# Row maxima of a stacked attention: split on GpSimd, scores three batches ahead, part copies issued in another order

### Which function is being tuned?

```python
q = _split_heads(query @ wq.T + bq, B)
k = _split_heads(value @ wk.T + bk, B)
v = _split_heads(value @ wv.T + bv, B)
scores = jnp.einsum('bhqd,bhkd->bhqk', q, k) / scale
attn = jax.nn.softmax(scores, axis=-1)
ctx = jnp.einsum('bhqk,bhkd->bhqd', attn, v)
...
x = x + _L1_xattn_ref(_layernorm(x, axis=-1), ctx_1024, L1_xattn_wq, ...)
x = x + _L2_xattn_ref(_layernorm(x, axis=-1), ctx_1024, L2_xattn_WQ, ...)
x = x + _L3_attn_ref(_layernorm(x, axis=-1), L3_attn_Wq, ...)
x = x + _L3_xattn_ref(_layernorm(x, axis=-1), ctx_1024, ctx_1024, L3_xattn_Wq, ...)
```

### Which lines change?

All of it lies in the shared attention routine. GpSimd instead of VectorE splits the row maxima; the maxima have two buffers (`stack_max`). The scores run three batches ahead instead of two, and the maxima are turned two batches ahead instead of one; the first batches are written out ahead of the loop. ScalarE makes only the high part of the first half of the queries (and of the keys); VectorE makes the other high, mid and low parts. Both queues issue the part copies in the order half 0, then half 1, and the copies of the self attention's keys are cut into halves as well. `direct = 0` means that all batches' maxima go into the stack by DMA; the branches of the code for `b < direct` (products with a table `peak_rows`) are never taken. The parts are laid out in a `peak_parts` of 128 columns, of which 48 are used.

```diff
+            direct = 0
+
+            def placed(b):
+
+                return 32 * (len(range(direct + (direct + b) % 2, B, 2)) * n + (b - direct) // 2 + 1)
...
-                return 7 - b % 2 if grouped else 7
+                return 6 + b % 2 if grouped and b != 2 else 7
...
-            def stack_keys_of(queue, m, t):
-
-                if m == 2:
+            def stack_keys_of(queue, m, h, t):
+
+                if m == 0:
+                    queue.wait_ge(act_done, A.after("khigh"))
+                elif m == 1:
+                    queue.wait_ge(vec_done, V.after("kmid"))
+                else:
                     queue.wait_ge(pool_done, G.after("klow"))
-                else:
-                    queue.wait_ge(act_done, A.after(("khigh", "kmid")[m]))
                 for term in range(TERMS):
                     if KEY_PARTS[term] == m:
                         rows = slice(TILE * t + term, TILE * t + stack_rows, TERMS)
-                        queue.dma_start(key_stack[rows], key_parts[TILE * t:TILE * t + TILE, m]).then_inc(
-                            keys_stacked, 16)
+                        queue.dma_start(key_stack[rows, :, HB * h:HB * h + HB],
+                                        half(key_parts[TILE * t:TILE * t + TILE, m], h)).then_inc(
+                            keys_stacked_second if h else keys_stacked, 16)
...
+            def stack_copies(queue, t):
+
+                for h in range(2):
+                    for m in range(PARTS):
+                        stack_queries_of(queue, m, h, t)
+                        if not early:
+                            stack_keys_of(queue, m, h, t)
...
-                    for m in range(PARTS):
-                        stack_queries(m, 0)
-                    if not early:
-                        for m in range(PARTS):
-                            stack_keys(m)
-                    for m in range(PARTS):
-                        stack_queries(m, 1)
+                    stack_copies(sync, 0)
...
-                        if not early and 2 <= b:
-                            stack_ahead(sync, "L3", ahead_copies[2 * b - 4:2 * b - 2])
+                        if not early:
+                            at = 12 * (b - direct) // (B - direct)
+                            stack_ahead(sync, "L3", ahead_copies[at:12 * (b + 1 - direct) // (B - direct)])
...
-                    for b in range(B):
+                    turned(0, 0)
+                    scores(2, 0)
+                    turn_peaks(1)
+                    turned(0, 1)
+                    scores(2, 1)
+                    weigh(0, 0)
+                    scores(3, 0)
+                    scores(3, 1)
+                    for b in range(1, B):
                         turned(b, 0)
-                        if b + 1 < B:
-                            turn_peaks(b + 1)
+                        if b == 1:
+                            turn_peaks(2)
+                        if b + 3 < B:
+                            scores(b + 3, 0)
+                        weigh(b - 1, 1)
                         if b + 2 < B:
-                            scores(b + 2, 0)
-                        if b:
-                            weigh(b - 1, 1)
+                            turn_peaks(b + 2)
                         turned(b, 1)
-                        if b + 2 < B:
-                            scores(b + 2, 1)
-                        if b and not grouped:
+                        if b + 3 < B:
+                            scores(b + 3, 1)
+                        if not grouped:
...
-                    for h in range(2):
-                        act.wait_ge(pe_done, P.after(f"q{h}"))
-                        part(act, half(query_parts[:, 0], h), by_batch(6 + h), q_b).then_inc(
-                            act_done, A.step(f"qhigh{h}"))
-                    for h in range(2):
-                        act.wait_ge(vec_done, V.after(f"qrest{h}"))
-                        act.copy(half(query_parts[:, 1], h), half(query_rest, h)).then_inc(
-                            act_done, A.step(f"qmid{h}"))
-                    for m in range(PARTS):
-                        stack_queries_of(act, m, 0, 1)
+                    act.wait_ge(pe_done, P.after("q0"))
+                    part(act, half(query_parts[:, 0], 0), by_batch(6), q_b).then_inc(act_done, A.step("qhigh0"))
                     if not early:
-                        high_keys()
-                        stack_keys_of(act, 0, 1)
-                        mid_keys()
-                        stack_keys_of(act, 1, 1)
-                        stack_keys_of(act, 2, 1)
-                    for m in range(PARTS):
-                        stack_queries_of(act, m, 1, 1)
+                        act.wait_ge(pe_done, P.after("k"))
+                        part(act, key_parts[:, 0], by_batch(4, 2), k_b).then_inc(act_done, A.step("khigh"))
+                    stack_copies(act, 1)
...
-                        if b + 1 < B:
+                        if b < 2:
                             take_peaks(b + 1)
+                        if b and b + 2 < B:
+                            take_peaks(b + 2)
                         if b and not grouped:
...
+                    def peak_parts_of(m):
+                        return peak_parts[:].rearrange("p (t c) -> p t c", t=2)[:, :, HH * m:HH * m + HH]
+
+                    def split(b):
+
+                        high, mid, low = (peak_parts_of(j) for j in range(PARTS))
+                        whole, left = (x.rearrange("p (t q) -> p t q", t=2) for x in (stack_max[:, b % 2], row_rest[:]))
+                        at = 3 * (done + b)
+                        pool.wait_ge(half_max, 2 * (done + b) + 2)
+                        if done + b:
+                            pool.wait_ge(peaks_turned, done + b)
+                        pool.tensor_copy(high, whole).then_inc(part_made, 1)
+                        pool.wait_ge(part_made, at + 1)
+                        pool.tensor_tensor(left, whole, high, ALU.subtract).then_inc(part_made, 1)
+                        pool.wait_ge(part_made, at + 2)
+                        pool.tensor_copy(mid, left).then_inc(part_made, 1)
+                        pool.wait_ge(part_made, at + 3)
+                        pool.tensor_tensor(low, left, mid, ALU.subtract).then_inc(peaks_split, 1)
+
+                    for b in range(B):
+                        split(b)
...
+                    def query_parts_steps(h):
+                        high, mid, low = (half(query_parts[:, m], h) for m in range(PARTS))
+                        left = half(query_rest, h)
+                        if h:
+                            vec.wait_ge(pe_done, P.after("q1"))
+                            if q_b is None:
+                                ins = vec.tensor_copy(high, by_batch(6 + h))
+                            else:
+                                ins = vec.tensor_scalar(high, by_batch(6 + h), q_b, None, ALU.add)
+                            ins.then_inc(vec_done, V.step("qhigh1"))
+                            vec.wait_ge(vec_done, V.after("qhigh1"))
+                        else:
+                            vec.wait_ge(act_done, A.after("qhigh0"))
+                        rest(vec, left, by_batch(6 + h), q_b, high).then_inc(vec_done, V.step(f"qrest{h}"))
+                        vec.wait_ge(vec_done, V.after(f"qrest{h}"))
+                        vec.tensor_copy(mid, left).then_inc(vec_done, V.step(f"qmid{h}"))
+                        vec.wait_ge(vec_done, V.after(f"qmid{h}"))
+                        vec.tensor_tensor(low, left, mid, ALU.subtract).then_inc(vec_done, V.step(f"qlow{h}"))
...
-                        out = row_max[:].rearrange("p (t q) -> p t q", t=2)[:, :, HB * h:HB * h + HB]
+                        if done + b >= 2:
+                            vec.wait_ge(peaks_split, done + b - 1)
+                        out = stack_max[:, b % 2].rearrange("p (t q) -> p t q", t=2)[:, :, HB * h:HB * h + HB]
                         vec.tensor_reduce(out, psum[:, 2 * h:2 * h + 2, :].rearrange("p t (i k) -> p t i k", k=T), AXIS_X,
...
-                    def split(b):
-
-                        high, mid, low = (peak_parts[:].rearrange("p (t m q) -> p t m q", t=2, m=PARTS)[:, :, j]
-                                          for j in range(PARTS))
-                        whole, left = (x[:].rearrange("p (t q) -> p t q", t=2) for x in (row_max, row_rest))
-                        at = 3 * (done + b)
-                        vec.wait_ge(half_max, 2 * (done + b) + 2)
-                        if done + b:
-                            vec.wait_ge(peaks_turned, done + b)
-                        vec.tensor_copy(high, whole).then_inc(part_made, 1)
-                        vec.wait_ge(part_made, at + 1)
-                        vec.tensor_tensor(left, whole, high, ALU.subtract).then_inc(part_made, 1)
-                        vec.wait_ge(part_made, at + 2)
-                        vec.tensor_copy(mid, left).then_inc(part_made, 1)
```

(127 more changed lines are left out.)

7 lines of the change are left out of this document (1 added, 6 removed).

### Where does the old version spend its time?

One profiled execution on the slowest core, in us unless ns is written; L12 is line 12 of the kernel. 1 busy time (PEld: TensorE's weight loads), 2 busy tenths in 40 slices (PEclk: granted clock), 3 DMA queues, 4 the chain that ended last, 5 costly groups with the idle time before them and its releaser, 6 DMA issues. The chain is left out here.

```text
span 870.6 us, 13152 instructions
## 1 busy us (share of the span) xinstructions
PE 551.5 (63%) x5101; PEld 305.2 (35%) x5110; DVE 549.7 (63%) x1173; ACT 342.1 (39%) x556; POOL 165.4 (19%) x121
## 2 busy tenths in 40 slices
PE   5999963773671437447545446489976587467654
PEld 2365541442321314323333224243343243323322
DVE  4798954776587458687000358557765587468667
ACT  3156643545465224354232324433322234223435
POOL 2894430000107100013000000005641200300010
PEclk9799975555695556756555557679987577758755
DMA  9300112000002020002000020000002211110000
GB/s 373 159 1 1 37 42 74 4 4 0 0 3 74 1 74 4 3 0 69 11 2 2 11 65 4 2 1 0 1 0 82 74 39 40 34 41 4 3 1 24
DMA packets 20156, 29.63 MB, mean 34 GB/s; under 512 B 3774, under 2 KB 15614, under 8 KB 19454
## 3 DMA queue, kind: packets, MB, share of 16 engines
q1 hardware_dynamic: 15342, 24.08, 8.1%
q10 hardware_dynamic: 4752, 4.72, 1.7%
HBM read 11.56 MB, written 0.52 MB: 14 GB/s over the span
## 5 line engine op out<-in xcount | busy, mean ns | idle before, releaser
L862 DVE TENSOR_REDUCE row_max<-psum 128x8 f32<-128x1024 f32 x80 | 96.4, 1218 | 58.4 <-PE psum L612 57.8
L748 ACT ACTIVATE probsT<-psum 128x1024 f32<-128x1024 f32 x64 | 65.6, 1024 | 81.3 <-PE psum L642 80.8
L338 POOL TENSOR_TENSOR residual<-residual,weights_L 128x1024 f32<-128x1024 f32 x7 | 15.0, 2147 | 270.5 <-DVE normed L309 186.2
L642 PE MATMUL psum<-scratch 51*128 51x128 bf16 x640 | 42.9, 275 | 33.7 <-DMA scratch<-peaksT 30.2
L612 PE MATMUL psum<-scratch 48*128 48x128 bf16 x640 | 43.8, 281 | 30.5 <-DMA scratch<-scratch 26.3
L2258 PE MATMUL psum<-normedT_padded,weights_L 128*128 128x512 f32 x128 | 62.3, 631 | 0.0
L2073 PE MATMUL psum<-scratch,weights_L 128*32 128x8 f32 x1016 | 37.5, 211 | 37.1 <-ACT scratch L2115 37.1
L327 PE MATMUL psum<-weights_C,normed 128*128 128x128 f32 x80 | 20.4, 421 | 47.3 <-DVE normed L309 47.3
L2041 DVE TENSOR_TENSOR residual<-residual,psum 128x1024 f32<-128x1024 f32 x1 | 1.2, 1220 | 76.1 <-PE psum L2086 76.1
L612 PEld LDWEIGHTS psum<-scratch 48*128 48x128 bf16 x640 | 27.2, 122 | 59.7 <-issue 52.0
L642 PEld LDWEIGHTS psum<-scratch 51*128 51x128 bf16 x640 | 24.5, 116 | 60.7 <-DMA scratch<-peaksT 42.1
(11 more groups left out here) (360 smaller groups left out, 1227.2 us busy)
## 6 DMA issues: line engine op xcount, KB each, us to landing
scratch<-scratch SPq DMA_DIRECT2D x34, 128.0 KB
scratch<-scratch SPq DMA_DIRECT2D x60, 64.0 KB
scratch<-scratch ACTq DMA_DIRECT2D x60, 64.0 KB
weights_L<-in_L SPq DMA_DIRECT2D x1, 3160.0 KB, 19.1
weights_L<-in_L SPq DMA_DIRECT2D x1, 2561.0 KB, 24.7
weights_L<-in_L SPq DMA_DIRECT2D x1, 1958.0 KB, 13.1
weights_L<-in_L SPq DMA_DIRECT2D x1, 1476.0 KB, 6.9
scratch<-ternary_L SPq DMA_DIRECT2D x10, 128.0 KB
```

The source lines that it names most:

```text
L642: last = pe.matmul(by_batch(4 + t)[:, i], tile_of(key_stack, t, HB * h + i, b, stack_rows + PARTS), tile_of(query_stack, t, HB * h + i, b, ...
L748: act.activation(flat(probsT[:, heads]), banks(4, 2) if bias is None else flat(biased_scores[:, heads]), ACT.Exp, scale=scale if bias is N ...
L862: vec.tensor_reduce(out, psum[:, 2 * h:2 * h + 2, :].rearrange("p t (i k) -> p t i k", k=T), AXIS_X, ALU.max).then_inc(half_max, 1)
```

### How long did it take before?

| | |
|---|---|
| time, median of 3 runs | 873.42 us (872.66 to 874.88) |
| profiled execution's own time | 872.53 us |
| its span in the trace | 870.6 us |
| mean granted TensorE clock | 0.699 of full speed |
| TensorE matmul busy | 551.5 us (63%) |
| VectorE busy | 549.7 us (63%) |
| ScalarE busy | 342.1 us (39%) |
| GpSimd busy | 165.4 us (19%) |

### Did it help?

New time over old: 0.9578, so faster.

The changed kernel takes 835.7 us (median of 4 runs, 835.42 to 838.62) against 873.04 us before on the same chip (4 runs): ratio 0.9578, 95% interval 0.9551 to 0.9606. The forecast was 849 us, between 834 and 866, so the time lies inside the range, near its fast end. The profiled span fell from 870.6 to 833.4 us, by 37.2.

The account below looks back on a forecast made before the run. The prediction took copy issue to bound each start and alternating VectorE and TensorE work the loop, with TensorE the limit afterwards. Starts 6 plus loops 20, less a discount of 2, took 24 us off 873.4: 849 us, range 834 to 866.

Parts of the forecast that it names:

- VectorE loses 0.8 us a batch: Batch loop: without the four small splits of the maxima and their gaps, about 0.8 us per batch leaves VectorE.
- Turning two batches ahead hides the DMA: Batch loop: turning earlier hides the DMA of the maxima, for which TensorE waited 30.2 us over all 40 batches.
- VectorE's relief and the hidden DMA overlap and count 0.5 us a batch: Batch loop: the two gains overlap, TensorE then being the limit; 0.5 us for each of 40 batches, 20 us.
- The start, 6 us for 1.5 in each of four cross attentions: Attention starts: ScalarE issues copies about 2 us earlier; net 1.5 us in four cross attentions, 6 us, self attention nothing.
- The 0.5 us that GpSimd's split was to give back: Attention starts: GpSimd's split costs some 0.5 us, an estimate, against the about 2 us from earlier copies.
- The discount of 2 us for the longer written-out beginning: Batches written out ahead of the loop: their greater length takes 2 us off the 26 us gain.
- The way to the other side: Loop: small GpSimd operations cost nearly 1.18 us, four take 5.5 us a batch, ending near 897 us; slower given 0.07.

### Why was the prediction right in its direction and small in size?

**The measured outcome and its main cause.** The forecast was 24 us off 873, to 849; the kernel took 835.7, 4.2% less, inside the range given. Of the 37.2 us of span, 29.0 came out of the loops over the batches (in each attention, from the first turned product to the last group of them). There each batch, 4.9 us long on average in the middle of layer 1's loop, was held by two circles of nearly the same length (a circle is a chain of waits that leads from a batch back to the same place in the next). One ran through TensorE's queue: the maxima were turned one batch after their scores, so scores, maximum, split and turning followed each other in every batch (5.2 us in layer 1 with GpSimd's split; 4.3 to 4.5 by way of the DMA of the maxima once the split was cut to one operation). The other was VectorE's own work, 4.47 us with the split. The new order removes the first, GpSimd's split shortens the second to 3.62. Beside a kernel with the new start alone (loops 199.3 us), the split on GpSimd alone left the loops at 200.7, the order alone at 192.1, and both together at 174.2. So of the 25.1 us the order gives 7.2 alone, the split by itself nothing clear of scatter (-1.4), and 19.3 come only from the two together. These sums are of one traced execution each.

**VectorE loses 0.8 us a batch: right in size, wrong as a gain by itself.** In layer 1 VectorE's batch shrank from 4.47 to 3.62 us, by 0.85. In the old order that was worth nothing in sum: GpSimd's four operations take 1.06 us where VectorE's took 0.80, and the split's length stood on TensorE's path. With three of its four operations left out, in the old order, the loops fell by 18.0 us, to 182.7. In layer 3's self attention the split alone even cost 5.9 us of loop (44.7 to 50.6; the kernel before had 47.3): there GpSimd's four operations took 1.9 to 2.8 us in most batches. Its cross attention gained 4.2.

**Turning two batches ahead hides the DMA: right, but the DMA wasn't all that it hides.** TensorE's wait for it ahead of the turned products fell from 30.2 to 19.9 us, and the five waits left are those of the five attentions' first batches. The prediction spread the 30.2 us over all 40 batches; the first batches, which this change doesn't reach, made up 15.5 of them (about 3.1 each; after the change 19.9, since the self attention's rose to 7.46). So 14.7 us could be hidden, and all of them were. The order also halved TensorE's wait for the split; the prediction named no such wait, although in the trace before TensorE's weight loads wait 33.3 us for it (in total, over 33 waits, the longest 1.9):

```profile
PEld psum L624 <- DVE peak_parts L880: 33.3, 33, 1.9
```

The same row after the change:

```profile
PEld psum L638 <- POOL peak_parts L864: 17.0, 25, 1.2
```

In layer 1's later batches what is left costs nothing: with the split cut to one operation the last three steps from batch to batch stayed at 3.6, 3.6 and 3.1 us.

The Trainium skill, "TensorE: Matmul & The Clock Gate", section "Step-by-step: what each phase is for", says that matmuls stay in program order and only weight loads are pulled ahead; the trace of the old order with GpSimd's split agrees, with 0.92 us idle ahead of a turning while score products stood behind it.

**The step that failed: VectorE's relief and the hidden DMA overlap and count 0.5 us a batch, less than either alone, since TensorE itself is then the limit.** The term came out at 29.0 / 40 = 0.72 us a batch instead of 0.5, 29.0 instead of 20. The two don't overlap; each is needed for the other. And TensorE did not stay at its lower clock. The old order with GpSimd's split and its idle gaps, over two of the slowest batches of layer 1:

```profile
330.33:340.78 10.45, 8.62 (x134) 5.15 (x136) 7.46 (x15) 4.62 (x6) 1.65 (x8) 0.50 0.02 4
```

and the changed kernel over two batches of the same attention (columns: window, us, busy of PE, PEld, DVE, ACT, POOL with counts, granted clock, DMA share, GB/s):

```profile
322.37:329.62 7.25, 5.39 (x139) 3.56 (x131) 7.04 (x15) 4.65 (x7) 1.65 (x8) 1.00 0.02 6
```

At the higher clock TensorE's share of two batches is 5.39 us and VectorE's 7.04 of 7.25: VectorE is the limit, not TensorE. In the self attention VectorE is busy 10.01 of 10.08 us of two batches. What the clock gave by itself wasn't separated from the order, and it stands as a rival for part of the gain: in the kernel before, four batches of layer 1 in a row took 5.38, 4.47, 5.38 and 4.47 us. The long ones ran at a mean granted clock of 0.61 and 0.57, and in each VectorE waited 0.73 us for scores; the short ones ran at 0.75 and 1.00, and there VectorE's queue had no such wait. One of each, and the wait:

```profile
332.14:337.52 5.38, 4.08 (x65) 2.47 (x65) 4.41 (x12) 2.77 (x4) 0.00 (x0) 0.61 0.01 2
347.37:351.84 4.47, 2.62 (x65) 1.71 (x65) 4.23 (x13) 1.99 (x4) 0.00 (x0) 1.00 0.03 6
```

```profile
335.54 1.23 DVE L862 TENSOR_REDUCE row_max<-psum 128x8 f32<-128x1024 f32 x1 [0.73 <-PE psum L612]
```

So in these batches TensorE's circle was the longer one only where the clock was low, and the new order went with a higher clock (layer 1's loop: 0.65 before, 0.80 after).

**The start, 6 us for 1.5 in each of four cross attentions: right in sum, by luck in its parts.** From the first high part to the first turned product the five attentions became 5.7 us shorter. The new start alone gave 5.7 us by its ratio (0.9934). Layers 0 to 2 gave 1.1 to 1.7 us each; the layer 3 cross attention only 0.6, so the four cross attentions gave 4.6; the self attention, counted with nothing, 1.1. The 0.5 us that GpSimd's split was to give back came from no row; its first split takes 0.3 us longer than VectorE's. Putting the old start back into the changed kernel cost more, 1.16% or about 10 us, with some 4 us of uncertainty from the two ratios; starts, loops and tails show 4.8 of it, and the rest stays open.

**The discount of 2 us for the longer written-out beginning: right that it costs.** The second step from batch to batch grew from 4.5 to 5.5 us in each of layers 0 to 2, about 3 us, which the 29.0 us of gain already allow for.

**The way to the other side, small GpSimd operations at nearly 1.18 us: it didn't come.** They take 0.20 and 0.22 us, 1.06 for the four with their handoffs; only in the self attention did four take up to 2.8.

### What carries over to other kernels?

When two circles of about the same length hold a loop, taking one away gives little, and the runs that undo one part at a time show it: relief of VectorE alone changed nothing in sum, the order alone 7 us, both 25. Before an engine is relieved, follow the chain from one batch to the next through the queue that is executed in order: an operation moved to another engine stays in the circle until the instruction that waits for it is issued a batch later. The next limit is read off a steady batch in the same way: here VectorE, busy 7.04 us of 7.25 in layer 1. A sum over stages can hide opposite effects: the 0 of VectorE's relief was +5.9 us in one attention and -4.2 in another. And a total of waits is worth only what the change can reach: half of the 30.2 us lay in the first batches.

### What did the runs show of the hardware?

GpSimd's 128x16 operations take 0.20 to 0.22 us, 0.02 to 0.05 longer than VectorE's (0.17). But six of the changed kernel's 160, all in layer 3's self attention, took about 1.1 us:

```profile
678.35 1.23 DVE L954 TENSOR_TENSOR probsT<-probsT,weights_L 128x1024 f32<-128x1024 f32 x1
678.57 1.07 POOL L862 CAST peak_parts<-row_rest 128x16 bf16<-128x16 f32 x1
```

GpSimd's cast ends with VectorE's operation on two SBUF operands, 679.64 and 679.58. The Trainium skill, "SBUF — State Buffer", section "SBUF: two separate sides", says that when a VectorE operation with two SBUF inputs and a GpSimd operation that reads SBUF meet, the one that starts first holds the other off for the whole instruction; the trace agrees for these six, each begun while VectorE's masking of 1.2 us ran. The other way round it doesn't show: four of these maskings began while a GpSimd operation of 0.22 us was still running, and took 1.23 us against 1.22 for those that met none. Nor did the cross attentions' products of two SBUF operands on VectorE change: they take 0.22 us whether a GpSimd operation overlaps them (24 times) or not. No run of its own tested it.
